# Graph attention on one Trainium2 core: two row vectors turned as narrow columns and spread over the partitions through DRAM, with both ends of the program reordered

## The edit

- f2 of graphs 1 to 15 is turned by one transpose of 4 columns, copied by ScalarE (4x128), written to DRAM and read back into f2_b on 128 partitions. Graph 0 keeps the wide turn, with a copy to f2_b. The mask of layer 1 reads f2_b.
- Reciprocals are turned by one transpose of 16 columns, copied (16x128), written to DRAM and read back into recip_b. Only the second half of the last graph keeps the wide way. The wide copy s_wide of the others is gone.
- y_out is the memory of th (the gate); the wait on the store goes from apply to tanh. s_wide shares the memory of f2_b.
- Start: the identity and the gate's bias are loaded later; the first mask of graph 0 goes from GpSimd to VectorE; ScalarE runs one exponent on a small tile first.
- End: the last graph's gate_sum goes from GpSimd to VectorE.
- All tick tables and the banks of misc are drawn anew, with the waits that follow; 12 of 32 turned units are copied by VectorE, where 9 were.

```diff
-AT_LOAD_X = (-741,)
-AT_PACK = (-460, -451, -443, -426, -419, -378, -377, -378)
-AT_TURN_F2 = (-172,)
-AT_TURN_RECIP = (102, 155)
-AT_TURN_Y = (259, 261)
-AT_NORMALISE = (105, 174)
-AT_MASK_Z = (-148, -147, -129, -127)
-AT_NODE = (-280, -235, -226, -222)
-AT_RECIP = (92, 140)
-AT_STATS_2 = (261, 261)
-AT_APPLY = (266, 275)
-AT_COPY_RECIP = (100, 153)
-BY_VECTOR = (1, 2, 4, 6, 9, 16, 19, 20, 26)
+AT_LOAD_X = (-318,)
+AT_PACK = (-13, -7, -1, 5, 11, 50, 44, 57)
+AT_TURN_F2 = (-185,)
+AT_TURN_RECIP = (83, 156)
+AT_TURN_Y = (245, 249)
+AT_COPY_F2 = (-185,)
+AT_SEND_F2 = (-171,)
+AT_SPREAD_F2 = (-165,)
+AT_SEND_RECIP = (84, 164)
+AT_SPREAD_RECIP = (93, 170)
+AT_NORMALISE = (108, 191)
+AT_MASK_Z = (-150, -140, -127, -122)
+AT_NODE = (-303, -230, -221, -219)
+AT_RECIP = (72, 137)
+AT_STATS_2 = (245, 251)
+AT_APPLY = (258, 265)
+AT_COPY_RECIP = (82, 159)
...
-        y_out = sb("y_out", [P, NT, H])
+
+        y_out = th[:].rearrange("p k n -> p (k n)").rearrange("p (t i) -> p t i", t=NT)
...
-        s_wide = sb("s_wide", [P, NT, HPH, DK])
+        f2_t = sb("f2_t", [NT, P])
+        f2_b = sb("f2_b", [P, N])
+        rec_t = sb("rec_t", [HPH * NT, 2, P])
+
+        s_wide = f2_b[:].rearrange("p (t j d) -> p t j d", t=NT, j=HPH)
+        f2_d = nc.dram_tensor("f2_d", (NT, P), F32, kind="Internal").ap()
+        rec_d = nc.dram_tensor("rec_d", (2, HPH, NT, P), F32, kind="Internal").ap()
...
-            sp.dma_start(ident[:], eye).then_inc(consts_in, 16)
             sp.dma_start(fc_in, w_fc).then_inc(consts_in, 16)
             sp.dma_start(attn_in[:], w_attn).then_inc(consts_in, 16)
-            sp.dma_start(gate_b[:], bg).then_inc(consts_in, 16)
...
-                sp.dma_start(dst, y_out[:]).then_inc(stored, 16)
+                sp.dma_start(dst, y_out).then_inc(stored, 16)
+
+            def send_f2(g):
+                sp.wait_ge(f2_copied, g + 1)
+                wait(sp, f2_in, 16 * (g - 1))
+                sp.dma_start(f2_d, f2_t[:]).then_inc(f2_out, 16)
+
+            def spread_f2(g):
+                sp.wait_ge(f2_out, 16 * g)
+                wait(sp, z_masked, NT * g)
+                sp.dma_start(f2_b[:], f2_d.rearrange("t q -> (t q)").unsqueeze(0).to_broadcast([P, N])).then_inc(f2_in, 16)
+
+            def send_recip(g, half):
+                sp.wait_ge(rec_copied, 2 * g + half + 1)
+                wait(sp, rec_in, 16 * (2 * g + half))
+                sp.dma_start(rec_d[half].rearrange("j t q -> (j t) q"), rec_t[:, half]).then_inc(rec_out, 16)
+
+            def spread_recip(g, half):
+                sp.wait_ge(rec_out, 16 * (2 * g + half + 1))
+                wait(sp, c_done, 2 * g + half)
+                sp.dma_start(recip_b[:], rec_d[half].rearrange("j t q -> j (t q)").unsqueeze(1)
+                             .to_broadcast([HPH, DK, N])).then_inc(rec_in, 16)
...
                 if tick == WEIGHTS_IN:
+                    sp.dma_start(gate_b[:], bg).then_inc(bias_in, 16)
...
-            pe.wait_ge(consts_in, 64)
+            pe.wait_ge(consts_in, 32)
...
             def turn_f2(g):
                 pe.wait_ge(f_done, 2 * NT * (g + 1))
                 if g == 0:
+                    pe.wait_ge(ident_in, 16)
                     pe.wait_ge(wf_done, 1)
-                wait(pe, x1_copied, 2 * (g - 1) + 2)
-                for t in range(NT):
-                    last = turn(misc[BANK_F2][:, t * P:t * P + P], f12[:, g % 2, 1, t:t + 1].to_broadcast([P, P]),
-                                ident[:])
-                last.then_inc(f2_rows, 1)
+                wait(pe, z_copied, 4 * (g - 1) + 4)
+                if g > 0:
+                    turn(misc[BANK_F2][0:NT, 0:P], f12[:, g % 2, 1], ident[:]).then_inc(f2_turned, 1)
+                else:
+
+                    for t in range(NT):
+                        last = turn(misc[BANK_F2][:, t * P:t * P + P], f12[:, 0, 1, t:t + 1].to_broadcast([P, P]),
+                                    ident[:])
+                    last.then_inc(f2_turned, 1)
 
             def turn_recip(g, half):
-                pe.wait_ge(rec_wide, 2 * g + half + 1)
+                if (g, half) == (B - 1, 1):
+                    pe.wait_ge(rec_wide, 1)
+                else:
+                    pe.wait_ge(rec_done, 2 * g + half + 1)
                 if half == 0:
-                    if g + 1 < B:
-                        wait(pe, qk_lo, 4 * (g + 1) + 1)
-                    else:
-                        wait(pe, v_done, 2 * g + 1)
+                    if g + 2 < B:
+                        wait(pe, f2_copied, 1 * (g + 2) + 1)
+                    else:
+                        if g + 1 < B:
+                            wait(pe, z_copied, 4 * (g + 1) + 4)
+                        else:
+                            if g >= 1:
+                                wait(pe, rec_copied, 2 * (g - 1) + 2)
+                            else:
+                                wait(pe, v_done, 2 * g + 1)
                 if half == 1:
                     if g + 2 < B:
                         wait(pe, z_copied, 4 * (g + 2) + 2)
                     else:
                         if g + 1 < B:
-                            wait(pe, v_done, 2 * (g + 1) + 2)
+                            wait(pe, v_done, 2 * (g + 1) + 1)
                         else:
-                            wait(pe, applied, 4 * (g - 1) + 2)
-                for qt in range(NT):
-                    last = turn(misc[BANK_ROWS[half]][:, qt * P:qt * P + P],
-                                s_wide[:, qt].rearrange("p j d -> p (j d)"), ident[:])
-                last.then_inc(rec_rows, 1)
+                            wait(pe, rec_copied, 2 * g + 1)
+                if (g, half) == (B - 1, 1):
+                    for qt in range(NT):
+                        last = turn(misc[BANK_ROWS[half]][:, qt * P:qt * P + P],
+                                    s_wide[:, qt].rearrange("p j d -> p (j d)"), ident[:])
+                    last.then_inc(rec_rows, 1)
+                else:
+                    rec = s_rec[:, half * HPH:half * HPH + HPH].rearrange("p j t -> p (j t)")
+                    turn(misc[BANK_ROWS[half]][0:HPH * NT, 0:P], rec, ident[:]).then_inc(rec_rows, 1)
...
             def normalise(g, half):
                 dve.wait_ge(c_mm, 4 * g + 2 * half + 2)
-                dve.wait_ge(rec_copied, 2 * g + half + 1)
+                if (g, half) == (B - 1, 1):
+                    dve.wait_ge(rec_copied, 2 * B)
+                else:
+                    dve.wait_ge(rec_in, 16 * (2 * g + half + 1))
                 wait(dve, gate_mm, 2 * g)
                 wait(dve, ds_done, 2 * g)
                 vec.tensor_tensor(c_t[:, half], ps_c[:], recip_b[:], ALU.mult).then_inc(c_done, 1)
...
             def mask_z(g, t):
                 if t == 0:
-                    dve.wait_ge(f2_rows, g + 1)
+                    if g == 0:
+                        dve.wait_ge(f2_copied, 1)
+                    else:
+                        dve.wait_ge(f2_in, 16 * g)
                 dve.wait_ge(mask_b if t >= 2 else mask_a, g + 1)
                 wait(dve, z_turned, NT * (g - 1) + t + 1)
-                vec.tensor_tensor_reduce(z[:, t], misc[BANK_F2][:], mask_add[:, g % 2, t], 1.0, -BIG,
+                vec.tensor_tensor_reduce(z[:, t], f2_b[:], mask_add[:, g % 2, t], 1.0, -BIG,
                                          ALU.add, ALU.max, z_max[:, t:t + 1]).then_inc(z_masked, 1)
...
+            def gate_sum(g):
+                dve.wait_ge(u_done, g + 1)
+                dve.wait_ge(ds_done, 2 * g + 2)
+                vec.tensor_tensor(summ[:], summ[:], diff[:], ALU.add).then_inc(y2_done, 1)
...
+            def mask_front(g):
+                dve.wait_ge(adj_loaded, 16 * g + 16)
+                vec.tensor_scalar(mask_add[:, g % 2, 0:2], adj_in[:, 0:2], 0.0, MASKED,
+                                  ALU.is_equal, ALU.mult).then_inc(mask_a, 1)
...
                 dve.wait_ge(sum_valid, 2 * g + half + 1)
+                wait(dve, rec_rows, 2 * (g - 1) + half + 1)
                 vec.reciprocal(s_rec[:, hs], s_val[:, hs]).then_inc(rec_done, 1)
-                dve.wait_ge(rec_done, 2 * g + half + 1)
-                wait(dve, rec_rows, 2 * g + half)
-                vec.tensor_copy(s_wide[:], s_rec[:, hs].rearrange("p j t -> p t j").unsqueeze(3)
-                                .to_broadcast([P, NT, HPH, DK])).then_inc(rec_wide, 1)
+                if (g, half) == (B - 1, 1):
+                    dve.wait_ge(rec_done, 2 * B)
+                    dve.wait_ge(z_masked, NT * B)
+                    vec.tensor_copy(s_wide, s_rec[:, hs].rearrange("p j t -> p t j").unsqueeze(3)
...
-            act.wait_ge(half_done, 2)
+            act.wait_ge(half_done, 1)
+
+            fun(warm[:], neg_half[:], ACT.Exp).then_inc(warmed, 1)
...
             def apply(g, n):
                 if n == 0:
                     act.wait_ge(rstd2, 4 * g + 4)
-                    wait(act, stored, 16 * g)
...
             def copy_recip(g, half):
```

(136 more changed lines are left out.)

99 lines of the change are left out of this document (33 added, 66 removed).

## The computation

```python
def gat(x, adj):                      # layer 1, 16 graphs
    h = einsum('bni,oi->bno', x, W_fc)
    f1, f2 = h @ a1, h @ a2           # two numbers for each node
    s = leaky_relu(f1[:, :, None] + f2[:, None, :], 0.2)
    attn = softmax(where(adj == 0, -1e9, s), axis=2)
    return elu(attn @ x)

def mha(x, adj):                      # layer 2, 8 heads of 32
    q, k, v = x @ Wq.T, x @ Wk.T, x @ Wv.T
    s = where(adj != 0, q @ k.T / sqrt(32), -inf)
    c = softmax(s) @ v
    gate = sigmoid(concat([c, x]) @ Wg.T + bg)
    return gate * x + (1 - gate) * c

x = layernorm(x + gat(x, adj))
out = layernorm(x + mha(x, adj))
```

## The kernel as it stood

| | |
|---|---|
| median of 3 runs | 990.29 us (989.08 to 990.51) |
| profiled execution: time, span | 990.29 us, 988.5 us |
| PE busy | 930.2 us (94%) |
| DVE busy | 862.8 us (87%) |
| ACT busy | 788.1 us (80%) |
| POOL busy | 288.8 us (29%) |
| DMA queue of the program | 102.11 MB, 41.0% of 16 engines |
| load of x, 512 KB, issue to landing | 3.9 us median |
| pack of q and k, 128 KB, issue to landing | 2.8 us median |

### Profiler output for the unedited kernel

One profiled execution on the slowest core, in us unless ns is written; L12 is line 12 of the kernel. 1 busy time (PEld: TensorE's weight loads), 2 busy tenths in 40 slices (PEclk: granted clock), 3 DMA queues, 4 the chain that ended last, 5 costly groups with the idle time before them and its releaser, 6 DMA issues. The chain is left out here.

```text
span 988.5 us, 21395 instructions
## 1 busy us (share of the span) xinstructions
PE 930.2 (94%) x6916; PEld 716.4 (72%) x6916; DVE 862.8 (87%) x2363; ACT 788.1 (80%) x1905; POOL 288.8 (29%) x308
## 2 busy tenths in 40 slices
PE   1689999999999999999999999999999999999994
PEld 1566877878777787877778787777878777787652
DVE  5589989899999989999998999999899999988761
ACT  1368887988888798888879888887988888898772
POOL 2312124231412423141242314124232412420212
PEclk9799999999999999999999999999999999999996
DMA  5072803634245363424536352453634244343401
GB/s 185 21 183 54 211 26 87 170 76 127 69 110 134 87 170 82 123 69 110 133 87 170 82 135 58 112 130 87 171 86 127 64 112 107 87 108 86 108 1 43
DMA packets 64061, 103.48 MB, mean 105 GB/s; under 512 B 9264, under 2 KB 27088, under 8 KB 63952
## 3 DMA queue, kind: packets, MB, share of 16 engines
q1 hardware_dynamic: 63952, 102.11, 41.0%
HBM read 26.58 MB, written 8.39 MB: 35 GB/s over the span
## 5 line engine op out<-in xcount | busy, mean ns | idle before, releaser
L810 ACT ACTIVATE probs<-ps_s,s_min 128x512 f32<-128x512 f32 x512 | 360.0, 703 | 112.8 <-DVE s_min L620 100.9
L620 DVE CUSTOM_DVE_ANT_0 ps_s<-ps_s,mask_add 128x512 f32<-128x512 f32 x512 | 354.2, 695 | 61.2 <-PE ps_s L352 58.9
L363 PE MATMUL ps_t<-ident,probs 128*128 128x128 f32 x2048 | 310.0, 274 | 2.1 <-DVE probs_t L610 0.5
L363 PEld LDWEIGHTS ps_t<-ident,probs 128*128 128x128 f32 x2048 | 247.0, 140 | 84.1 <-issue 38.0
L352 PE MATMUL ps_s<-qk_pack 128*128 128x512 f32 x512 | 254.1, 497 | 5.8 <-DMA qk_pack<-stage 3.1
L801 ACT COPY probs_t<-ps_t 128x512 f32<-128x512 f32 x368 | 220.2, 598 | 1.2 <-PE ps_t L363 1.2
L352 PEld LDWEIGHTS ps_s<-qk_pack 128*128 128x128 f32 x512 | 96.6, 189 | 51.4 <-ACT probs L810 25.6
L461 PE MATMUL misc<-x_in,z_t 128*128 128x256 f32 x512 | 126.9, 382 | 0.0
L378 PE MATMUL ps_c<-probs_t,v 128*32 128x256 f32 x2048 | 123.8, 382 | 0.2 <-ACT probs_t L801 0.2
L938 POOL TENSOR_TENSOR diff<-x_t,c_t 128x1024 f32<-128x1024 f32 x16 | 38.1, 2379 | 253.5 <-DVE c_t L628 253.5
L810 ACT ACTIVATION_READ_ACCUMULATOR probs<-ps_s,s_min 128x1 f32 x512 | 107.4, 210 | 0.0
(11 more groups left out here) (75 smaller groups left out, 1378.2 us busy)
## 6 DMA issues: line engine op xcount, KB each, us to landing
qk_pack<-stage SPq DMA_DIRECT2D x512, 128.0 KB, 2.8
adj_in<-adj SPq DMA_DIRECT2D x16, 1024.0 KB, 7.1
x_in<-x SPq DMA_DIRECT2D x16, 512.0 KB, 3.9
out<-y_out SPq DMA_DIRECT2D x16, 512.0 KB, 3.2
probs_t<-wq_t SPq DMA_DIRECT2D x1, 256.0 KB, 7.0
probs_t<-wk_t SPq DMA_DIRECT2D x1, 256.0 KB, 7.2
probs_t<-wv_t SPq DMA_DIRECT2D x1, 256.0 KB, 7.3
probs_t<-wg_t SPq DMA_DIRECT2D x1, 256.0 KB, 7.5
```

The costliest lines, as they stand in the source:

```text
L363: last = turn(ps_t[u % 2][:, kt * P:kt * P + P], probs[:, u % 2, kt * P:kt * P + P], ident[:])
L620: vec.tensor_tensor_reduce(ps_s[u % 2][:], ps_s[u % 2][:], mask_add[:, g % 2, qt], -SCALE, BIG, ALU.add, ALU.min, s_min[:, u:u + 1]).then_ ...
L810: fun(probs[:, u % 2], ps_s[u % 2][:], ACT.Exp, bias=s_min[:, u:u + 1], scale=-1.0, accum_out=s_sum[:, h, qt:qt + 1]).then_inc(s_exp, 1)
```

## Timing with the edit

New time over old: 1.0054, so slower.

The changed kernel takes 995.02 us (median of 7 runs, 992.24 to 995.87) against 989.4 us before (7 runs): a ratio of 1.0054, with a 95% interval of 1.0042 to 1.0065. It is slower by 5.6 us; 971 us was forecast, with a range up to 982.

What follows compares the result with a forecast made beforehand. TensorE, busy 122.14 of 123.00 us, was taken to bound the steady part. From 990 us, 17 for the turns, 4 at the end and 2 at the start left 967; with new waits 971 us, range 962 to 982.

Steps and rivals of the forecast that it cites:

- TensorE bounds the steady part, so only what it no longer does counts: Steady part: TensorE is busy 122.14 of 123.00 us, VectorE has 9 us free and ScalarE 17, so only TensorE's savings count.
- 4 us aside for new waits: Whole kernel: some gain is lost to new waits, as VectorE's load is near TensorE's; likeliest time 971 us, not 967.
- The turns give 17 us: Steady part: three of four transposes leave each of 46 wide turns, 0.33 to 0.40 us each; 17 us in the sum.
- VectorE stays under TensorE's load: Steady part: VectorE loses an 864 ns copy per reciprocal turn, takes three more probability copies per graph, and stays below TensorE's load.
- The ends give 4 and 2 us: End: earlier apply ticks and VectorE's faster sum save about 4 us; start: shorter load queue and first mask on VectorE, 2.
- To the other side: SyncE's waits in order hold back packs and loads, 1004 us: SyncE's DRAM waits make TensorE wait 0.8 us at each of 46 trips, 37 us in all; chance of slower 0.06.
- A trip takes some 6 us: Turned f2 and reciprocals: each DRAM round trip, write then read, takes some 6 us by the profile page's landings.

## Review

### Why the prediction was wrong

The main cause of the loss is a pair, and together it costs 25.6 us. First, the redrawn order puts two operations of GpSimd for the gate (diff, which is x - c, and summ, which is 4c, both 128x1024) on top of VectorE's second residual and elu sum of layer 1. These then take 1.85 and 1.41 us inside the loop of scores, where they take 0.69 each alone and took 1.08 and 0.69 in the kernel before. Second, the reciprocals are read back by a transfer of 4 x 32 x 512 that is slow (8.0 us for the second half of a graph) and delays what is behind it. The runs of the changed kernel with each mended, the first by moving VectorE's second normalise (the product times the reciprocals) and diff and summ 11 ticks earlier, the second by cutting each read in four or by turning wide again without DRAM:

| | diff and summ late, as in the change | second normalise, diff and summ early |
|---|---|---|
| wide turns, no trip | 1001.2 us | 984.1 us |
| narrow turns, one read of 4 x 32 x 512, as in the change | 995.0 us | 999.0 us |
| narrow turns, four reads of 32 partitions | 983.5 us | 969.4 us |

From 969.4 us the late place of diff and summ adds 14.1 us and the slow read another 11.5, which makes 995.0. Taken in the other order the shares differ, 29.6 us for the slow read and 4.0 back for the late place; the sum of 25.6 does not. With the fast reads and only the normalise moved early, diff and summ left where they meet the residual, the kernel took 985.0 us; so the 14 us come with diff and summ and not with the normalise. Over 16 graphs the second residuals and elu sums together take 48.9 us in the changed kernel and 25.9 in the one of 969.4 us. A rival is that diff and summ also stand ahead of GpSimd's own rows of x1 there; but the trace of the changed kernel shows no engine that waited for these rows. The two causes hold each other up: with the slow read the early place was worse than the late one, 999.0 against 995.0 us, as VectorE waited 19.5 us for reciprocals between 130 and 850 us. In the changed kernel itself the reciprocals came in time in most graphs, 1.4 us (median) ahead of the normalise, and what VectorE waited for was x, 9.9 us; that the 11.5 us come by these late loads is likely from this, but no run separates it.

- **"TensorE bounds the steady part, so only what it no longer does counts."** Right for the kernel before: between 130 and 850 us it waited 4.3 us. This is the step that failed for the kernel after. TensorE waits 22.4 us there, 17.3 of them for exponents and copies in the loop whose masks come late. The prediction set 4 us aside for new waits (from 967 to 971 us), with VectorE's load as the reason; the runs showed 25.6 us, from the place of diff and summ and from the slow read. A bound that is read from the trace before holds for the order before, and the change drew all orders anew.
- **"The turns give 17 us."** The size was right, the conditions were not. With the same order and a fast read, narrow against wide turns give 1001.2 - 983.5 = 17.7 us, and 984.1 - 969.4 = 14.7 us in the early order, 0.38 and 0.32 us for each of 46 turns, copies and weight loads with them. The forecast of 0.33 to 0.40 us rested on four turns that took 0.44 us together in the chain. With the slow read only 1001.2 - 995.0 = 6.2 us are left.
- **"VectorE stays under TensorE's load."** It did by its sum, 115.06 us of 123 after and 113.95 before. A sum doesn't see that two operations grow from 1.8 to 3.3 us at one place, where ScalarE then waits 2.61 us for a mask. The run with nine copies on VectorE instead of twelve took 1029.4 us, so that division of the work was not the remedy; 969.4 us was reached with all twelve.
- **"The ends give 4 and 2 us."** Measured by spans: 5.7 us behind the last score and 0.6 us ahead of the first, 6.3 together, for 6 forecast. The sum fits better than its parts: 5.7 us came where 4 were forecast, and 0.6 where 2 were. Of the named causes at the end, the chain of the kernel after shows the last sum at 1.24 us where it took 2.35, and graph 14's output at 0.84 us, ahead of the last copy of probabilities, where it stood with 1.47 us ahead of the last reciprocals.
- **"To the other side: SyncE's waits in order hold back packs and loads, 1004 us."** The right side, and half of the mechanism. The loads did come late: adj took 10.5 us to land where it took 7.1, x 6.3 where it took 3.9, and VectorE waited 9.9 us for x between 130 and 850 us. But what held adj was the read itself, and not SyncE's order: with four reads in its place, in the same order, adj landed in 6.7 us and the wait for x was 0.7 us. For x the read explains a part: it still took 5.0 us to land there, and 3.9 with wide turns and no trip; the rest stays open. TensorE's waits for packs were 2.7 us, where the forecast of 1004 us put 37 us of waits.
- **"A trip takes some 6 us."** Too short: from the issue of the write to the last landing of the read it was 7.5 us for the first half of a graph and 9.6 for the second (medians), 8.0 of these for the read. That figure had been taken from the landings of other transfers, which took 3.9 us for x and 2.8 us for a pack and have other shapes.

That the read uses few engines is argued from its records of landing: each read of 4 x 32 x 512 has 5, the first 1.0 us after the issue and the other four between 6.7 and 8.0 us (second half, medians), against 16 for f2's read of 128 x 512 with the same bytes. The Trainium skill, page "DMA: Bandwidth & Descriptors", section "Rules for kernel authors", says that an outermost dimension smaller than 16 confines a transfer to at most that many engines. The trace agrees: there are four late records with 4 rows outermost, and with 32 rows outermost there are 16 for each of the four reads, which land in 2.4 to 2.5 us each.

That diff makes the residual wait shows in the times too: diff runs from 601.14 to 603.53 us, the residual that starts at 602.23 ends at 604.08, 0.55 us behind it; summ ends at 604.98, and the elu sum at 605.52. The Trainium skill, page "SBUF — State Buffer", section "SBUF: two separate sides", says that VectorE with two inputs from SBUF and GpSimd reading SBUF share a pair of ports, held for a whole instruction. This trace agrees, as the residual has two inputs from SBUF and ends only after diff. An operation with one input is stretched too: with diff and summ moved behind GpSimd's second norm of layer 1 the kernel took 993.9 us, and VectorE's two rows of x1 beside diff went from 0.41 to 1.00 and 1.21 us.

Left open: what else in the new order costs or gives. The kernel before and the best one, 969.4 us, differ by 20.4 us; the turns (14.7) and the ends (6.3) make 21.0, so little is left for all the rest. The new order and ends with wide turns and with diff and summ early took 984.1 us, 5.7 under the kernel before, which is again about what the ends give; no run took the order without the ends. That the narrow turns would help in the order before was not shown: there, with the trip, the kernel took 1122.8 us, as the trip had no room. Why the second half's read takes 8.0 us and the first half's 5.4 was not tried.

### What to carry to other kernels

A change that shortens the busiest engine's work pays only as far as the loop behind it keeps pace: read where GpSimd's long operations fall among VectorE's two-input ones, not only the sums. A read that spreads a few rows over all partitions should be given with many rows outermost (here four transfers of 32 partitions, worth 11.5 us with diff and summ late and 29.6 us with them early), and its place in the order should follow from its own landing time and not from a transfer of another shape. When an experiment removes a wait and the time stays, look for the same time behind another name before the theory is dropped: twice here it had moved, to a transfer and to another operation.

### What was unexpected of the hardware

- The same 256 KB took 3.1 us as 128 rows, 5.4 to 8.0 us as 4 groups of 32, and 3.6 to 3.9 us as four transfers of 32 rows; and a load of 1 MB issued behind the slow one took 10.5 us, where it took 6.7 behind the fast ones.
- GpSimd is stretched as well: summ takes 1.37 us where it meets VectorE's stretched residual and elu sum, and 1.04 us where it meets neither.
- A wait for a transfer can stand in the profile's waits as "issue": with the second normalise, diff and summ early and the slow read kept, 17.6 of 19.5 us did.
